# Maxima 28 pairs ahead of the scores instead of 32, and the row shifts carried through DRAM by GpSimd's own queue

### What is the reference?

```python
x = x + _L0_attn_ref(_layernorm(x, axis=-1), Wq, Wk, Wv, Wo)
x = x + _L0_ffn_ref(_layernorm(x, axis=-1), wr, br, w1, b1, w2, b2)
# in _L0_attn_ref, q and k after the rotary factors, (B, H, S, hd):
scores = jnp.einsum('bhqd,bhkd->bhqk', q, k) / math.sqrt(hd)
attn = jax.nn.softmax(scores, axis=-1)
ctx = jnp.einsum('bhqk,bhkd->bhqd', attn, v)
```

### What was edited?

A constant MAX_LEAD = 28 sets how many pairs are made before the first score; in step t the pairs 2t+28 and 2t+29 follow, counted from the iteration's own first pair. So the last four pairs of an iteration are made in its own steps 0 and 1 (those of the last iteration as well), and then come the next iteration's. The stores and the load of the shifts move from SyncE's queue into GpSimd's program, behind the split of the same half, each behind a tiny tensor_tensor on GpSimd ("gate"). SyncE keeps the other transfers in their order.

```diff
+MAX_LEAD = 28
@@ attend
+        gate_pool = sb("gate_pool2", [P, 2])
+        gated = sem("gated2")
-        def store_shift(sp, m, hf, par):
-            sp.wait_ge(neg_split, 2 * m + hf + 1)
+        def pass_gate(n):
+            if not (isinstance(n, int) and n == 0):
+                nc.gpsimd.wait_ge(gated, n)
+            nc.gpsimd.tensor_tensor(gate_pool[:, 1:2], gate_pool[:, 0:1], gate_pool[:, 0:1], ALU.add).then_inc(gated, 1)
+
+        def store_shift(pool, m, hf, par):
+            pool.wait_ge(neg_split, 2 * m + hf + 1)
+            pass_gate(4 * m + 2 * hf)
             for a in range(PIECES):
-                sp.dma_start(shift_rows[hf, a].rearrange("r (k q) -> k r q", k=4),
-                             neg_pieces[:, hf, a, :]).then_inc(shift_out[hf], 16)
-            sp.wait_ge(shift_out[hf], SHIFT_STORE * (m + 1))
-            sp.dma_start(exp_q[par][PRODUCTS:SCORE_ROWS, :, hf * HALF:(hf + 1) * HALF],
-                         shift_rows[hf, :, 0:16].rearrange("a (j c) q -> a j (c q)", j=G)).then_inc(shift_in[hf], 16)
+                pool.dma_start(shift_rows[hf, a].rearrange("r (k q) -> k r q", k=4),
+                               neg_pieces[:, hf, a, :]).then_inc(shift_out[hf], 16)
+            pool.wait_ge(shift_out[hf], SHIFT_STORE * (m + 1))
+            pass_gate(4 * m + 2 * hf + 1)
+            pool.dma_start(exp_q[par][PRODUCTS:SCORE_ROWS, :, hf * HALF:(hf + 1) * HALF],
+                           shift_rows[hf, :, 0:16].rearrange("a (j c) q -> a j (c q)", j=G)).then_inc(shift_in[hf], 16)
@@ block.sync
-            store_shift(sp, 0, 0, 0)
             def iteration(i, par, last=False):
-                store_shift(sp, i, 1, par)
...
-                if not last:
-                    store_shift(sp, i + 1, 0, 1 - par)
@@ block.gpsimd
-            for hf in range(2):
-                split_shift(0, hf)
-            with pool.Fori(1, NIT) as m:
+            def shift(m, par):
                 for hf in range(2):
                     split_shift(m, hf)
+                    store_shift(pool, m, hf, par)
+            shift(0, 0)
+            with pool.Fori(0, NIT // 2 - 1) as pair:
+                shift(2 * pair + 1, 1)
+                shift(2 * pair + 2, 0)
+            shift(NIT - 1, 1)
@@ block.tensor
-                        if k == 1 and not last:
-                            if t == 0:
-                                pe.wait_ge(max_in[1 - par], (i + 2 + par) * (MAX_LOAD // 2))
-                            for u in range(2):
-                                max_pair(i + 1, 1 - par, hf, 2 * (t % TILES) + u)
+                        if k == 1:
+                            for u in range(2 * t + MAX_LEAD, 2 * t + MAX_LEAD + 2):
+                                if u == 2 * M_HALF and not last:
+                                    pe.wait_ge(max_in[1 - par], (i + 2 + par) * (MAX_LOAD // 2))
+                                if u < 2 * M_HALF:
+                                    max_pair(i, par, u // M_HALF, u % M_HALF)
+                                elif not last:
+                                    max_pair(i + 1, 1 - par, u // M_HALF - 2, u % M_HALF)
-            for u in range(2 * M_HALF):
+            for u in range(MAX_LEAD):
                 max_pair(0, 0, u // M_HALF, u % M_HALF, prev=u >= M_HALF)
```

More of the change, by code:

```diff
@@ L528, in _ @@
             pool.wait_ge(zero_set, 1)
-            for hf in range(2):
-                split_shift(0, hf)
-            with pool.Fori(1, NIT) as m:
+            nc.gpsimd.memset(gate_pool[:], 0.0).then_inc(zero_set, 1)
+            pool.wait_ge(zero_set, 2)
+            def shift(m, par):
                 for hf in range(2):
                     split_shift(m, hf)
+                    store_shift(pool, m, hf, par)
[4 more added lines that the diff above has]
+            shift(NIT - 1, 1)
         @block.vector
```

### Where does the old version spend its time?

How to read it: one execution, slowest core, us unless ns; L and a number is a source line. 1 busy time by engine, 2 the same in 40 slices (tenths; PEclk the granted TensorE clock), 3 DMA queues, 4 the chain that set the end, 5 groups by cost and what they waited for, 6 DMA issues and landing times. The chain is left out here.

```text
span 1030.7 us, 20019 instructions
## 1 busy us (share of the span) xinstructions
PE 898.4 (87%) x5185; PEld 297.0 (29%) x5186; DVE 795.6 (77%) x1174; ACT 635.9 (62%) x1212; POOL 153.5 (15%) x274
## 2 busy tenths in 40 slices
PE   4735899999999999999999999999987487369996
PEld 2410122222222222222222222222214476236664
DVE  6929799999999999999999999999901466636664
ACT  1220488888888888888888888888884011023331
POOL 4650000000000000000000000000000143314444
PEclk9765699999999999999999999999997666579999
DMA  4555132241332522414224133252334842322221
GB/s 112 181 168 177 46 97 78 81 124 56 103 96 62 134 60 87 116 54 122 76 80 126 52 104 94 63 134 55 92 119 132 290 135 89 81 51 74 67 68 33
DMA packets 62173, 102.24 MB, mean 99 GB/s; under 512 B 19915, under 2 KB 40782, under 8 KB 55905
## 3 DMA queue, kind: packets, MB, share of 16 engines
q1 hardware_dynamic: 58752, 95.06, 32.4%
q0 software_dynamic: 2816, 6.32, 1.8%
q10 hardware_dynamic: 576, 0.53, 0.2%
HBM read 76.55 MB, written 25.84 MB: 99 GB/s over the span
## 5 line engine op out<-in xcount | busy, mean ns | idle before, releaser
L542 DVE TENSOR_REDUCE neg_max<-m_ps 128x1 f32<-128x1024 f32 x512 | 601.6, 1219 | 59.9 <-PE m_ps L604 58.8
L578 ACT ACTIVATE probs<-s_ps 128x512 f32<-128x512 f32 x1024 | 553.9, 597 | 137.6 <-PE s_ps L623 132.9
L623 PE MATMUL s_ps<-exp_q,exp_k 75*128 75x512 bf16 x1024 | 311.7, 386 | 3.6 <-ACT probs L578 3.6
L634 PE MATMUL o_ps<-probs,v_sb 128*9 128x512 f32 x2048 | 268.6, 596 | 0.9 <-ACT probs L578 0.7
L604 PE MATMUL m_ps<-max_k,max_q 56*128 56x512 bf16 x1024 | 170.9, 398 | 30.2 <-DVE neg_max L542 16.4
L623 PEld LDWEIGHTS s_ps<-exp_q,exp_k 75*128 75x128 bf16 x1024 | 60.3, 97 | 291.0 <-ACT probs L578 288.9
L517 POOL TENSOR_TENSOR neg_pieces<-neg_t,zero_row 128x32 bf16<-128x32 f32 x32 | 8.1, 252 | 632.3 <-DVE neg_t L548 632.3
L604 PEld LDWEIGHTS m_ps<-max_k,max_q 56*128 56x128 bf16 x1024 | 48.8, 93 | 181.1 <-issue 114.9
L1175 DVE TENSOR_TENSOR pre<-h_ps,b_sb 128x512 f32<-128x512 f32 x40 | 27.7, 692 | 46.6 <-PE h_ps L1229 46.6
L634 PEld LDWEIGHTS o_ps<-probs,v_sb 128*9 128x9 f32 x2048 | 30.4, 88 | 106.4 <-ACT probs L578 90.1
L1208 ACT COPY x_t<-xt_ps 128x128 f32<-128x128 f32 x40 | 10.6, 266 | 72.8 <-PE xt_ps L1237 72.8
(11 more groups left out here) (117 smaller groups left out, 497.7 us busy)
## 6 DMA issues: line engine op xcount, KB each, us to landing
max_q<-q_parts SPq DMA_DIRECT2D x68, 192.0 KB
max_k<-k_parts SPq DMA_DIRECT2D x68, 192.0 KB
exp_q<-q_parts SPq DMA_DIRECT2D x48, 192.0 KB
exp_k<-k_parts SPq DMA_DIRECT2D x48, 192.0 KB
ctx_raw<-ctx_sb SPq DMA_DIRECT2D x32, 256.0 KB, 3.3
raw<-ctx_raw SPq DMA_DIRECT2D x8, 1024.0 KB, 6.3
q_parts<-qk_pieces SPq DMA_DIRECT2D x4, 768.0 KB, 3.6
k_parts<-qk_pieces SPq DMA_DIRECT2D x4, 768.0 KB, 3.6
```

Of the source, the lines that this page charges most:

```text
L542: nc.vector.tensor_reduce(neg_max[:, hf, col:col + 1], m_ps[u % 2][:], mybir.AxisListType.XY, ALU.max, negate=True).then_inc(m_free, 1)
L578: nc.scalar.activation(probs[t % 2][:, j, :], s_ps[s_bank(par, n)][:], ACT.Exp, scale=QK_SCALE).then_inc(exp_done, 1)
L623: nc.tensor.matmul(s_ps[s_bank(par, n)][:], exp_k[par][0:SCORE_ROWS, j, kc * P:(kc + 1) * P], exp_q[par][0:SCORE_ROWS, j, hf * HALF:(hf + ...
L634: last = nc.tensor.matmul(o_ps[j * QUAD:j * QUAD + VW, :], v_sb[par][:, kc, j, :], probs[t % 2][:, j, :], start=(kc == 0), stop=(kc == TIL ...
```

### How fast was the old version?

| what | value |
|---|---|
| time, median of 3 runs (lowest to highest) | 1033.0 us (1032.86 to 1035.11) |
| the profiled execution: its own time, and its span | 1033.67 us, 1030.7 us |
| busy share of the span: PE, DVE, ACT, POOL | 87%, 77%, 62%, 15% |
| all 32 pairs of iteration 0 (78.0 to 113.7 us): PE busy, DVE busy, granted clock | 19.17 us, 35.35 us, 0.50 |
| last iteration, without pairs (746.7 to 784.0 us, 16 steps): PE busy, ACT busy | 32.16 us, 31.92 us |
| one half's shifts (first half of an iteration): last pair's matmuls begin; neg_t ready | 389.52 us; 392.64 us |
| the same half: GpSimd splits it; first store issued | 392.81 to 394.03 us; 394.06 us |
| DMA busy share, 376 to 380, 380 to 400, 400 to 404 us | 0.25, 0.47 to 0.64, 0.06 |

### What was predicted before the run?

TensorE was taken to bound the steady attention. From 1033.0 us, 4.5 us saved before the first score and 0.5 us added in the last iteration gave 1029.0 us, range 1027.5 to 1045 us.

### Did it help?

Run time went up by 17.6%.

The changed kernel took 1216.24 us (median of 4 runs, 1214.44 to 1217.0) against 1033.32 us for the kernel before beside it: ratio 1.1764, 95% interval 1.1744 to 1.1784. The profiled execution took 1217.0 us, with a span of 1215.2 us. In the experiments, two of the four runs of the kernel with the move alone were slower than the other two (1135.83 and 1137.21 us, at a mean granted clock of 0.87 and not 0.88 to 0.89), and the faster two are compared.

The account below looks back on a forecast made before the run.

Parts of the forecast that it names:

- The bound: Steady attention: TensorE limits it, busy 626.63 of 626.90 us, about 240 steps of 2.61 us; the change leaves its work alone.
- The length of the way on a clear path: Shifts on GpSimd: split's end 1.4 us, stores, two gates, load 2.3 us; by estimate 8.3 to 8.5 us of 9.7.
- a separate queue escapes the backlog: Shift transfers: GpSimd's own queue should spare most of SyncE's load-burst delay, 9.2 us from neg_t's end to the load's issue.
- The price of the other side: Second half's stores in the stack-load burst: if engines cause the extra 4.7 us, 15 stalls of 3.4 us, 1080 us; slower 0.35.
- The saving before the first score: Before the first score: four fewer pairs at VectorE's pace, 1.13 us each, save 4.5 us.
- a spare of 1.3 us: Shifts' deadline with the shorter lead: 9.7 us remain for GpSimd's way of 8.3 to 8.5 us, about 1.3 us left.
- two steps with maxima pairs in the last iteration: Last iteration, steps 0 and 1: the moved pairs make steps 2.61 us instead of 2.33, about 0.5 us more together.

### Why was the prediction wrong?

**The main cause.** The second half's shifts now travel while the iteration's stack loads, some 3 MB (an estimate from the 41.55 MB that shrinking them in 14 iterations took away), are in flight. The change took the shift transfers out of SyncE's program, where they stood ahead of those loads, and gave them a queue of their own, so nothing holds the loads back: the reduction of an iteration's last pair releases both, and in a traced half the first load was issued 0.05 us before neg_t was ready. The queue of their own did not spare the shifts the loads. Their way from neg_t (the finished half's maxima) to the first score became 18.4 us where some 10 us were left, TensorE stood still for 8.1 to 9.9 us in each of 15 iterations (135 us), and behind such a stall it ran at 1.2 GHz for 4 to 10 us (50 us more busy time in all). With the loads' bytes taken away and all their transfers kept, every stall vanished but that of the first iteration, whose loads kept their size, and the kernel took 1043.97 us instead of 1216.24 us; the kernel before took 1036.09 us beside it.

**The bound (right).** The prediction held that TensorE bounds the steady part, so that a wait of its is lost in full. It was: 134.7 us more idle and 50.1 us more busy add up to 184.8 us, and the span grew by 184.5 us.

**The length of the way on a clear path (right in sum, by luck in its terms).** The prediction summed splitting, gates, three stores and the load on GpSimd to 8.3 to 8.5 us; its terms as named add up to 8.2 us. With the loads' bytes taken away the way measured 8.4 us in a traced half, because two errors cancelled: GpSimd issues one such store in 0.70 us and not in 1.0, so the stores took 3.8 us and not 4.3, and a gate with its waits took 0.5 to 0.6 us and not 0.1.

**That a separate queue escapes the backlog (wrong, the step that failed).** The prediction took the slow way of first halves in the old trace (7.8 us from stores to load, against 3.1 us on a clear path) for a matter of order within SyncE's queue. In the changed kernel the same kind of stores took 8.5 us from GpSimd's queue; behind the loads in SyncE's own queue, with the lead of 28 alone, they took 8.7 us. Only stores that met no full-sized loads were quick, from either queue: 3.1 us from SyncE's ahead of the loads (up to the issue of the shifts' load), 3.8 us from GpSimd's ahead of the loads or after their end. The Trainium skill's page "DMA: Bandwidth & Descriptors", section "Issuing engines are not separate DMA queues", says that transfers of the scalar, sync and gpsimd engines end up on the same 16 DMA engines and interleave there, whoever issued them. By that, the trace agrees: with either queue the stores took about as long beside the loads. Which part of the path (the engines, or DRAM behind them) holds the small transfers up was not told apart.

**The price of the other side (right mechanism, far too small).** The prediction named this collision as its strongest alternative, at 3.4 us an iteration and 1080 us, with a chance of 0.35 for all slower outcomes. It charged the stores only, with 4.7 us, which is what they cost (8.5 against 3.8 us). Its range ended at 1045 us, below even its own price for this case. It left out that the load of the shifts travels in the same stretch: 7.5 us instead of some 2.4 us, another 5.1 us. Together they make 9.8 us over a spare of 1.3 us, 8.5 us of stall: measured 8.35 us in a traced half. And it left out the clock: 50.1 us of busy time over 15 stalls, 3.3 us each. With waits of only 2.1 us, in the kernel that had the short lead and SyncE's queue, the clock still took 28.7 us beside 29.4 us of waits.

**The saving before the first score (right in size, not always kept).** The prediction counted 4.5 us less for four maxima pairs. The first score began at 109.54 us instead of 113.74 us, 4.2 us earlier; but it begins at the clock of 0.50. In the changed kernel the third step's products with v came 4.0 us earlier than before (119.51 against 123.53 us), in the one whose loads were shrunk only 1.4 us (122.17 us), as its clock rose at 121 us and not at 116 us. That explains nearly all of the 12.1 us by which the small-load kernel's attention ended later than before (last copy of results at 795.45 against 783.39 us): 8.5 us for the step with the stall in the first iteration (11.16 us between two pairs instead of 2.63), 4.2 us for the two steps behind it at half clock (9.45 us instead of 5.2), some 0.5 us (the prediction's estimate) for two steps with maxima pairs in the last iteration, less 1.4 us, are 11.8 us.

**Neither half of the change was harmless.** The short lead with SyncE's queue took 1086.21 us, ratio 1.0462: the first half's shifts, behind the loads, were 2 us late. The move alone, at the old lead of 32 pairs, took 1114.04 and 1120.39 us in its faster two runs: in a traced half 19.4 us of way against 15.2 us from neg_t to the place of the first score, and 14 waits of 3.9 us on average. Holding the loads back until the second half's shifts were on their way took 1123.67 us (one run) and moved the stall, at 2.7 to 3.9 us, to the first half. The burst lasts about 24 us of an iteration's 42, and with the lead of 28 each half leaves only some 10 us for a way that is short enough on a clear path alone. A kernel with the shifts kept ahead of the loads in both halves was not run.

### What carries over to other kernels?

A small transfer with a deadline is protected by what stands ahead of it and by when the bulk loads start, and not by a queue of its own; before it is moved out of a queue, ask which loads its place in program order was holding back. Sum a way through DRAM with the times that its stores and its load have beside the bulk traffic, each of them, and keep the lead above that. Where TensorE is the bound, count the clock too: in these runs waits of 2 us cost on average as much again at half clock, and waits of 9 us a third more. There the number of times that the clock fell counted more than the length of the waits.

### What did the runs show of the hardware?

- Three 8 KB stores from GpSimd's own queue landed together in 3.8 us on a clear path and in 8.2 to 8.9 us while SyncE's loads of 192 KB ran at a DMA busy share of only about 0.5. A share of a half is no sign that a small transfer passes unhindered.
- The bytes of the loads did it and not the number of transfers or packets: with 53116 packets instead of 53117, but 60.85 MB instead of 102.40 MB, the load of the shifts landed in 2.1 to 2.4 us instead of up to 8.4 us.
- Short waits can cost clock. Behind a wait of 8.35 us the granted clock was 0.50 for 9.8 us. In the kernel with the lead of 28 alone it fell behind 8 of 14 waits on the shifts, behind one of 1.93 us and not behind one of 2.17 us. Counted by falls the price did not grow in step with the length of the wait; as an estimate from the added busy time it is 50.1 us over 15 falls behind waits of 9 us, 31.6 us over 14 behind waits of 3.9 us, and 28.7 us over 9 (with one in the first iteration) behind waits of about 2 us: 3.3, 2.3 and 3.2 us a fall.
- The Trainium skill's page "TensorE: Matmul & The Clock Gate", section "What's actually happening", holds that an idle TensorE falls back to 1.2 GHz; the 0.50 behind the 8.35 us agrees.
